# x1 loaded ahead of W1's transpose, which comes in two halves; the exponential's table asked for apart; new orders and PSUM banks

**Profiler page.** How to read it: one execution, slowest core, us unless ns; L and a number is a source line. 1 busy time by engine, 2 the same in 40 slices (tenths; PEclk the granted TensorE clock), 3 DMA queues, 4 the chain that set the end, 5 groups by cost and what they waited for, 6 DMA issues and landing times.

```text
span 76.5 us, 1534 instructions; the slowest of 8 cores (75.5 to 76.5 us)
## 1 busy us (share of the span) xinstructions
PE 69.8 (91%) x474; PEld 64.0 (84%) x474; DVE 49.9 (65%) x155; ACT 46.1 (60%) x92; POOL 20.8 (27%) x39
## 2 busy tenths in 40 slices
PE   1999989999999999999999999998799999999900
PEld 1788768889998999899999999997799898878800
DVE  4832458999959999979287556013851339869870
ACT  3313424999958999844799960599243236093610
POOL 3074728995185900034100080000000250000000
PEclk9999999999999999999999999999999999999998
DMA  0969999950000000000000000000000000000304
GB/s 9 192 148 300 223 341 297 319 197 17 0 0 0 0 4 0 0 9 0 0 0 0 0 0 13 0 0 0 0 4 0 0 9 0 0 0 20 117 0 137
DMA packets 2744, 4.50 MB, mean 59 GB/s; under 512 B 432, under 2 KB 1712, under 8 KB 2736
## 3 DMA queue, kind: packets, MB, share of 16 engines
q1 hardware_dynamic: 2592, 4.39, 20.6%
q10 hardware_dynamic: 144, 0.01, 0.1%
HBM read 3.88 MB, written 0.52 MB: 58 GB/s over the span
## 4 chain that ended last, share of the span: by engine, by line
PE 88%; DVE 4%; issue 2%; ACT 1%; DVEq 1%
PE bank L330 14%; PE bank L333 14%; PE bank L329 14%; PE bank L404 10%; PE bank L395 9%; PE bank L341 6%; PE bank L368 3%; PE bank L374 3%; PE bank L458 3%; PE bank L450 2%; PE bank L443 2%; PE bank L380 2%; PE bank L355 1%; PE bank L419 1%; PE bank L387 1%
## 5 line engine op out<-in xcount | busy, mean ns | idle before, releaser
L329 PE MATMUL bank<-c_hi,w_hi 128*128 128x248 f32 (+3 forms) x52 | 15.3, 294 | 0.0
L330 PE MATMUL bank<-c_hi,w_lo 128*128 128x248 f32 (+3 forms) x52 | 14.8, 284 | 0.0
L333 PE MATMUL bank<-c_lo,w_hi 128*128 128x248 f32 (+3 forms) x52 | 14.7, 284 | 0.0
L329 PEld LDWEIGHTS bank<-c_hi,w_hi 128*128 128x128 f32 x52 | 9.8, 189 | 0.1
L330 PEld LDWEIGHTS bank<-c_hi,w_lo 128*128 128x128 f32 x52 | 9.8, 189 | 0.1
L333 PEld LDWEIGHTS bank<-c_lo,w_hi 128*128 128x128 f32 x52 | 9.9, 190 | 0.0
L404 PE MATMUL bank<-w_raw,v 128*128 128x128 f32 x64 | 8.6, 277 | 0.0
L395 PE MATMUL bank<-agg,w_raw 128*128 128x256 f32 x32 | 8.3, 382 | 0.0
L404 PEld LDWEIGHTS bank<-w_raw,v 128*128 128x128 f32 x64 | 8.0, 192 | 0.2
L1259 POOL TENSOR_TENSOR mix_even<-h,p 128x256 f32<-128x256 f32 x2 | 1.7, 861 | 22.6 <-ACT p L797 22.6
L341 PE MATMUL bank<-warm_x,warm_w 128*128 128x512 f32 x13 | 6.3, 618 | 1.6 <-DVE warm_w L1108 1.6
(11 more groups left out here) (125 smaller groups left out, 167.2 us busy)
## 6 DMA issues: line engine op xcount, KB each, us to landing
w_raw<-lots SPq DMA_DIRECT2D x2, 544.0 KB, 9.5
x_in<-lots SPq DMA_DIRECT2D x4, 128.0 KB, 5.4
adj_in<-lots SPq DMA_DIRECT2D x4, 128.0 KB, 5.5
w_raw<-lots SPq DMA_DIRECT2D x1, 448.0 KB, 7.7
w_raw<-lots SPq DMA_DIRECT2D x1, 384.0 KB, 10.4
w_raw<-lots SPq DMA_DIRECT2D x1, 320.0 KB, 6.5
w_raw<-lots SPq DMA_DIRECT2D x1, 258.0 KB, 4.3
w_raw<-lots SPq DMA_DIRECT2D x1, 256.0 KB, 5.2
```

Of the source, the lines that this page charges most:

```text
L329: nc.tensor.matmul(out_ps, part(w_hi, name, block_), hi, start=first, stop=False)
L330: nc.tensor.matmul(out_ps, part(w_lo, name, block_), hi, start=False, stop=False)
L333: return nc.tensor.matmul(out_ps, part(w_hi, name, block_), lo, start=False, stop=last)
```

**Timings so far.**

| what | us |
|---|---|
| time, median of 3 runs (78.19 to 78.23) | 78.22 |
| profiled execution: its time; span of its slowest core | 78.3; 76.5 |
| TensorE (PE) busy, of the span | 69.8 (91%) |
| VectorE (DVE) busy | 49.9 (65%) |
| ScalarE (ACT) busy | 46.1 (60%) |
| GpSimd (POOL) busy | 20.8 (27%) |
| PE waits in the answer on waits: before its first product; before the gather of group 0; before the first mean square | 1.6; 0.8; 0.2 |

**Reference program.**

```python
h = relu(layernorm(x))
agg = eps * h + adj @ h
h = silu(rmsnorm(agg @ W1 + b1) * rms_weight)
x = x + h @ W2 + b2                       # layer 0
h = relu(layernorm(x))                    # h2
c = relu(bn1(h @ conv1_w.T))              # 1x1 convolution
x_conv = relu(bn2(conv17(c)) + h)         # 17 taps, padding 8
s = h @ w_se.T + b_se
A = exp(-squared_distances(s))            # mask is ones; the kernel multiplies by adj
x_nmp = A * adj @ relu(h @ w_msg.T + b_msg)
gi = concat([x_conv, x_nmp]) @ w_ih.T + b_ih ; gh = h @ w_hh.T + b_hh
r, z = sigmoid(gi_r + gh_r), sigmoid(gi_z + gh_z)
n = tanh(gi_n + r * gh_n)
out = x + (1 - z) * n + z * h
```

**Patch.** The load of x's pair 1 goes ahead of W1's transpose. The transpose's lot is cut in two; the first two of the four gram products are a task of their own, before `aggregate(0)`. Of the 13 products that only keep TensorE busy, 12 are left (8, 3, 1). `exp_table()` is a one-column exponential ahead of `p1_scaled(0)` on ScalarE, whose result nothing reads. Banks and the orders of all four engines' lists are new, the number of other tasks is the same.

```diff
--- before.py
+++ after.py
@@ -37,12 +37,13 @@
 SPLIT_FROM = W_AT["conv1"]
 CONV2_MID = W_AT["conv2"] + W_COLS["conv2"] // 2
 
-LOADS = {"w1t": (W_AT["w1t"], W_AT["w1"]), "w1": (W_AT["w1"], W_AT["b2"]), "w2": (W_AT["b2"], W_AT["b_msg"]),
+W1T_MID = W_AT["w1t"] + HC // 2 * (P + 1)
+LOADS = {"w1t_a": (W_AT["w1t"], W1T_MID), "w1t_b": (W1T_MID, W_AT["w1"]), "w1": (W_AT["w1"], W_AT["b2"]), "w2": (W_AT["b2"], W_AT["b_msg"]),
          "layer1": (W_AT["b_msg"], W_AT["conv2"]), "conv2_a": (W_AT["conv2"], CONV2_MID), "conv2_b": (CONV2_MID, W_AT["ih"]),
          "ih": (W_AT["ih"], W_AT["tap_sums"])}
 LOADS = {lot: slice(*ends) for lot, ends in LOADS.items()}
 
-LOADED = ["x0", "adj0", "w1t", "x1", "adj1", "w1", "x2", "adj2", "x3", "adj3", "w2", "layer1", "conv2_a", "conv2_b", "ih"]
+LOADED = ["x0", "adj0", "x1", "w1t_a", "w1t_b", "adj1", "w1", "x2", "adj2", "x3", "adj3", "w2", "layer1", "conv2_a", "conv2_b", "ih"]
 WIDTH = {lot: LOADS[lot].stop - LOADS[lot].start if lot in LOADS else PT for lot in LOADED}
 LOAD_AT = {}
 for _name in LOADED:
@@ -56,20 +57,20 @@
 V_AT = {n: i for i, n in enumerate(V_NAMES)}
 
 
-FIRST_BANK = (0, 1, 3, 1)
-SECOND_BANK = (7, 2, 6, 4)
-KEPT_BANK = (2, 7)
-SEED_BANK = (2, 1)
-MSG_BANK = (5, 1)
-DIST_BANK = (6, 6)
-NMP_BANK = (1, 6)
-P1_BANK = (3, 4)
-P0_P2_BANK = (7, 5)
-R_BANK = (1, 3)
-Z_BANK = (0, 0, 3)
-HN_BANK = (7, 4)
-IN_BANK = (4, 1)
-GRAM_BANK, BIAS_BANK = 1, 4
+FIRST_BANK = (0, 3, 5, 2)
+SECOND_BANK = (6, 4, 7, 1)
+KEPT_BANK = (0, 0)
+SEED_BANK = (4, 0)
+MSG_BANK = (3, 3)
+DIST_BANK = (4, 0)
+NMP_BANK = (4, 7)
+P1_BANK = (5, 7)
+P0_P2_BANK = (2, 1)
+R_BANK = (5, 6)
+Z_BANK = (5, 1, 5)
+HN_BANK = (6, 1)
+IN_BANK = (3, 4)
+GRAM_BANK, BIAS_BANK = 7, 4
 WARM = 8
 
 
@@ -305,8 +306,9 @@
 
             load_x(0)
             load_adj(0)
-            load_weights("w1t")
             load_x(1)
+            load_weights("w1t_a")
+            load_weights("w1t_b")
             load_adj(1)
             load_weights("w1")
             load_x(2)
@@ -348,11 +350,19 @@
                 at = W_AT["w1t"] + c * (P + 1)
                 return w_raw[:, at:at + n]
 
+
+            def gram_product(c):
+                return nc.tensor.matmul(bank[GRAM_BANK][:, 0:P + 1], w1t_block(c, P), w1t_block(c, P + 1), start=c == 0, stop=c == HC - 1)
+
+            def gram_matrix_half():
+                pe.wait_ge(raw_ready["w1t_a"], 16)
+                for c in range(HC // 2):
+                    gram_product(c)
+
             def gram_matrix():
-
-                pe.wait_ge(raw_ready["w1t"], 16)
-                for c in range(HC):
-                    last = nc.tensor.matmul(bank[GRAM_BANK][:, 0:P + 1], w1t_block(c, P), w1t_block(c, P + 1), start=c == 0, stop=c == HC - 1)
+                pe.wait_ge(raw_ready["w1t_b"], 16)
+                for c in range(HC // 2, HC):
+                    last = gram_product(c)
                 last.then_inc(gram_done, 1)
 
             def bias_squares():
@@ -550,168 +560,168 @@
             keep_warm(WARM)
 
             bias_squares()
-            keep_warm(2, bank[5][:])
+            keep_warm(3, bank[2][:])
+            gram_matrix_half()
             aggregate(0)
             gram_matrix()
-            keep_warm(1, bank[5][:])
+            keep_warm(1, bank[2][:])
             quadratic(0)
-            keep_warm(2, bank[5][:])
+            w1(0, 0)
+            pe.wait_ge(b1_mean_sq_ready, 1)
+            aggregate(1)
             mean_square(0)
-            w1(0, 0)
-            aggregate(1)
             w1(0, 1)
+            quadratic(1)
+            w1(1, 0)
+            w1(1, 1)
+            mean_square(1)
             rms_rows(0)
-            quadratic(1)
             pe.wait_ge(gram_ready, 1)
-            w1(1, 0)
+            aggregate(2)
             w1(0, 2)
-            mean_square(1)
-            aggregate(2)
             w1(0, 3)
-            w1(1, 1)
             rms_rows(1)
+            w1(2, 0)
             quadratic(2)
-            pe.wait_ge(b1_mean_sq_ready, 1)
-            aggregate(3)
             w1(1, 2)
             w1(1, 3)
+            mean_square(2)
+            aggregate(3)
             w2(0, 0)
+            rms_rows(2)
+            w2(0, 1)
             quadratic(3)
-            w2(0, 1)
-            mean_square(2)
             w2(1, 0)
+            w1(2, 1)
+            w2(1, 1)
+            pe.wait_ge(x1_ready, 1)
+            kept_by_features(0)
             mean_square(3)
-            w2(1, 1)
-            rms_rows(2)
-            w1(2, 0)
-            w1(2, 1)
-            rms_rows(3)
-            h2_by_features(0)
-            pe.wait_ge(x1_ready, 2)
-            w1(3, 0)
             w1(2, 2)
...
-            w2(2, 1)
             conv1(1)
-            pe.wait_ge(x1_ready, 1)
-            z_of_h2(0)
+            w2(3, 1)
             pe.wait_ge(c1_ready, 1)
             n_of_h2(0)
-            w2(3, 0)
             pe.wait_ge(c1_ready, 2)
-            kept_by_features(0)
-            kept_by_features(1)
-            w2(3, 1)
-            pe.wait_ge(gh_n_ready, 1)
-            conv2_p0_tap(0, 0)
+            seeds(0)
+            seeds(1)
             pe.wait_ge(x1_ready, 3)
             conv2_p1_tap(0, 0)
+            pe.wait_ge(x1_ready, 4)
+            conv2_p0_tap(0, 0)
+            conv2_p1_tap(0, 1)
             conv2_p0_tap(0, 1)
-            conv2_p1_tap(0, 1)
+            conv2_p1_tap(0, 2)
...
+            seeds(3)
+            conv2_p2_tap(0, 2)
             conv2_p1_tap(0, 7)
+            conv2_p2_tap(0, 3)
+            pe.wait_ge(dist_ops_ready, 1)
+            distances(0)
+            conv2_p2_tap(0, 4)
+            pe.wait_ge(c1_ready, 4)
+            conv2_p0_tap(1, 0)
             pe.wait_ge(c1_ready, 3)
-            distances(0)
-            conv2_p2_tap(0, 1)
-            pe.wait_ge(msg_sum_ready, 2)
-            seeds(2)
-            conv2_p2_tap(0, 2)
-            pe.wait_ge(msg_sum_ready, 1)
-            conv2_p0_tap(1, 0)
-            conv2_p2_tap(0, 3)
+            conv2_p1_tap(1, 0)
...
-            conv2_p2_tap(0, 8)
+            pe.wait_ge(dist_ops_ready, 2)
+            distances(1)
             conv2_p0_tap(1, 8)
-            conv2_p1_tap(1, 2)
+            conv2_p1_tap(1, 3)
             conv2_p2_tap(1, 0)
-            conv2_p1_tap(1, 3)
+            pe.wait_ge(exp_ready, 1)
+            gather(0)
+            conv2_p1_tap(1, 4)
             conv2_p2_tap(1, 1)
-            pe.wait_ge(dist_ops_ready, 2)
-            gather(0)
+            pe.wait_ge(p1_ready, 1)
+            r_of_h2(0)
+            pe.wait_ge(exp_ready, 2)
+            kept_by_features(2)
             conv2_p2_tap(1, 2)
-            conv2_p1_tap(1, 4)
+            conv2_p1_tap(1, 5)
             conv2_p2_tap(1, 3)
-            conv2_p1_tap(1, 5)
+            r_of_nmp(0)
             conv2_p2_tap(1, 4)
+            r_of_xc(0)
+            conv2_p2_tap(1, 5)
             conv2_p1_tap(1, 6)
-            conv2_p2_tap(1, 5)
-            pe.wait_ge(exp_ready, 1)
-            distances(1)
-            pe.wait_ge(conv_sum_ready, 1)
-            kept_by_features(2)
             conv2_p2_tap(1, 6)
+            conv2_p1_tap(1, 7)
+            pe.wait_ge(msg_sum_ready, 2)
+            n_of_nmp(0)
+            conv2_p2_tap(1, 7)
+            n_of_xc(0)
+            conv2_p2_tap(1, 8)
+            pe.wait_ge(tanh_r_ready, 1)
+            z_of_h2(0)
+            pe.wait_ge(p1_ready, 2)
+            gather(1)
+            z_of_nmp(0)
+            pe.wait_ge(gh_n_ready, 1)
+            r_of_h2(1)
+            z_of_xc(0)
+            r_of_nmp(1)
+            pe.wait_ge(conv_sum_ready, 2)
+            n_of_h2(1)
+            r_of_xc(1)
             pe.wait_ge(nmp_lo_ready, 1)
-            r_of_h2(0)
-            conv2_p1_tap(1, 7)
-            conv2_p2_tap(1, 7)
-            r_of_nmp(0)
-            conv2_p2_tap(1, 8)
-            pe.wait_ge(exp_ready, 2)
-            gather(1)
-            r_of_xc(0)
-            pe.wait_ge(p1_ready, 2)
-            n_of_nmp(0)
-            pe.wait_ge(p1_ready, 1)
-            r_of_h2(1)
-            z_of_nmp(0)
-            n_of_xc(0)
-            r_of_nmp(1)
-            z_of_xc(0)
-            r_of_xc(1)
-            pe.wait_ge(n_in_ready, 1)
-            n_of_h2(1)
-            pe.wait_ge(tanh_r_ready, 1)
             n_of_nmp(1)
-            kept_by_features(3)
+            pe.wait_ge(gh_n_ready, 2)
+            z_of_h2(1)
             n_of_xc(1)
             pe.wait_ge(tanh_z_ready, 1)
-            z_of_h2(1)
-            pe.wait_ge(tanh_r_ready, 2)
             z_of_h2(2)
+            kept_by_features(3)
             z_of_nmp(1)
             z_of_nmp(2)
             z_of_xc(1)
@@ -788,6 +798,10 @@
                 nc.scalar.activation(dist_l[32:64], s[32:64], ACT.Square, bias=col("seed_bias")[32:64])
                 nc.scalar.activation(dist_r[64:96], s[64:96], ACT.Square, bias=col("seed_bias")[64:96]).then_inc(dist_ops_ready, 1)
 
+            def exp_table():
+
```

(235 more changed lines are left out.)

**Predicted.** TensorE was taken to bound the kernel, busy from 1.6 us to the last product's end at 72.49 us. Terms: 78.22 - 0.79 (table) - 0.4 (start) + 0.15 (end) + 0.25 (middle) = 77.4 us, range 76.7 to 78.3.

**Effect.** New time over old: 0.9876, so faster.

The change took the time from 78.20 us (median of 4, 78.18 to 78.23) to 77.25 us (median of 4, 77.18 to 77.31): ratio 0.9876, 95% interval 0.9859 to 0.9893, or 0.95 us less. Some executions of any of these kernels are some per cent longer, with a lower granted clock on some cores; ratios here leave them out.

A forecast was written before the change was run, and what follows sets the result against it.

The forecast's parts named there:

- The stall: Before group 0's gather, TensorE idles 0.79 us behind table load, exponential and mask; early table request and distances remove it all.
- The start: Up to x1's landing and the first quadratic: one net product and part of the hidden stalls go, 0.4 us off.
- The two warming products behind the first quadratic form: At the start, TensorE's 0.81 us of filler goes and real work takes its place, though one is added earlier.
- The tail: At the end, `z_of_h2(1)` ahead of `n_of_xc(1)` brings n_input nearer TensorE's end; the chain behind ends later, 0.15 us added.
- The first tap waiting for the low part behind a layernorm: In the middle, VectorE runs pair 2's layernorm, about 1 us, ahead of `conv1_low(1)`; TensorE has less other work: 0.25 us added.
- The strongest way to the other side: First tap waits some 1.2 us for `conv1_low(1)` and the start gives nothing: 78.8 us; chance of slower overall 0.13.

**Why the prediction was right, and where its terms were not.**

The forecast was 77.4 us, faster; it came to 77.25. The main cause of the 0.95 us is the one named first: before the change TensorE stood still ahead of the gather of group 0, behind a mask, behind an exponential that ScalarE began only after the second set of distance operands and a table load of 1.28 us. In the kernel before, one line that asks for the table earlier brought the time to 0.9886 of what it was, where the whole change gives 0.9876. It shortened the stretch from the first convolution tap to the last product by 1.03 us (38.75 to 37.72); moving the exponential ahead of those operands, with no such line, did the same; the whole change took 1.17 us off (to 37.58).

- The stall, forecast at 0.79 us: right in kind, too small. 0.79 us was the idle time that the profile prints, counted from the modelled end of the last product. From start to start the gap was 1.06 us where 0.12 is usual, and the eight gather products behind the stall took 0.08 us more: 1.02 us, and 1.03 measured.
- What removed it: the forecast gave the table task and the earlier distances together. In the kernel before, the table task alone was enough, and so was the exponential moved ahead of the second distance operands. In the changed kernel the gather does not need the table task, having 2.76 us of slack; taken out alone it cost 0.56 us all the same, because VectorE's new list has the mask ahead of a sum that TensorE needs sooner. With that sum moved ahead of the mask, and no table task, the stretch was 37.58 us again.
- The start, forecast at 0.4 us off: this step failed. The first convolution tap started at 33.37 us against 33.34, in the median of eight cores, and at 33.83 against 33.73 on the slowest. The forecast took a lead won early for a lead kept. x1 did land sooner (its layernorm began at 5.39 against 7.21 us in the median core, where 0.9 us had been expected). On the slowest core the first quadratic form started 0.22 us later, at 9.17 against 8.95, with one more warming product ahead of it. Yet at the first second-layer weight product (17.98 against 17.58 us) TensorE had done more there: one more product of W1 (0.43) and one more mean square (0.37). That is 0.43 + 0.37 - 0.40 = 0.40 us ahead, an estimate from steps between starts, and what was forecast. It is gone at the first transpose of h2. The activation that this needs came 1.04 us later, 0.41 us of it by a quadratic form that VectorE's new list has ahead of the layernorm's statistics, and 0.63 us by a shift instruction on GpSimd that took 0.83 us instead of 0.20 beside a split of weights on VectorE; TensorE waited some 0.5 us. No term of the forecast had that wait. It is read from the traces, not tested by a run.
- x1's early load within that start: with x1 loaded late in the changed kernel, the way from the first quadratic form to the first tap took 25.29 us in the median core instead of 24.66, and the time was 0.993 of before's instead of 0.9876. The kernel before loads x1 late and needs 24.78 us, so the early load serves the new orders, which need x1 sooner. Whether it would help the kernel before was not tried.
- The two warming products behind the first quadratic form, from whose 0.81 us the forecast took part of its 0.4: that figure is the time of two overlapping records. They filled a wait for VectorE's quadratic form, which in the kernel before left TensorE idle for 0.22 us more even behind them; taking them out saves only as far as other work fills that wait.
- The tail, forecast at 0.15 us more: 0.13 measured (1.69 to 1.82 us from the last product to VectorE's end).
- The first tap waiting for the low part behind a layernorm, forecast at 0.25 us more: it did not happen. On the slowest core that low part was done at 33.36 us, and the products ahead of the first tap kept TensorE at work until 33.83. The strongest way to the other side, 78.8 us by the same wait, did not come either.

So the sum came near because misses cancelled: the stall gave 0.24 us more than forecast and the rest of that stretch 0.14 us more, 0.38 us in all, while the 0.4 us of the start did not come and neither did the 0.25 us of loss at the first tap. That they cancelled is luck. Of the 0.14 us (37.72 to 37.58) about 0.12 are a matter of where the stretch begins. Before, the first tap's record starts 0.03 us behind a product that takes 0.11 us, so 0.08 us of that product's work count in the stretch; and the new order has three full-width products inside the stretch in place of six half-width ones outside it now, 0.04 us less by their usual steps. So about 0.1 us of gain belongs to the start and not to this stretch, and the new orders outside the stall come out at about nothing. This is read from the steps, not tested.

**What to carry to other kernels.**

Where one engine is busy nine tenths throughout, look for the one place where it is not, follow it back through every engine's list, and try the one-line repair alone: here it was worth the whole change. A table load belongs in idle time, and so may the function itself; what counts is which in-order list stands behind it. Price a stall from start to start against the usual step, not by the idle time printed. A lead won at the start counts only if the next chain of small instructions on the other engines comes sooner too.

**What the hardware showed that was not expected.**

- The stretch from the first tap to the last product agreed within 0.05 us over eight cores in each of eight kernels' profiled executions, while the start of the first tap varied by 0.4 to 2.4 us over the cores of one execution. In the kernel before and the changed one (0.9 us each) this came from when TensorE's products went over to the upper of its two levels: from 5.9 us on one core and 7.7 us on another, with a granted clock of 1.00 on both. With x1 late, or in the executions where W1's transpose was late, waits for loads added to it. In each of the traces of before, of after and of the table task added to before, the slowest core was the one with the latest first tap or level with it; in the last of these TensorE waited 1.0 us for W1's transpose there.
- The eight gather products took 0.89 us behind an idle TensorE and 0.81 us without the idle time, at the same granted clock of 1.00.
- Switching ScalarE's tables cost the 1.28 us of the load with 0.02 us to the next activation, and no further load stood between the exponential and the tanh. The Trainium skill, "ScalarE: Activation LUTs", section "Table sets: the hidden batching unit", has the two in one set; the trace agrees.
- A GpSimd instruction of 128x2 elements, the layernorm's shift, took 0.83 us where it ran beside VectorE's split of 640 weight columns and 0.19 to 0.22 us beside nothing or most of VectorE's other instructions. In the two main traces it was stretched to 0.82 or 0.83 us once on each core, each time beside that split, at pair 1 before the change and at pair 0 after it; none of the other 112 took more than 0.48 us. An order on VectorE's list can so lengthen an instruction on another engine.
